# Attention with a mixture of experts: the residual's turns one batch later, and the halves of the value product in the other order

## The chip, the cores and the metric

One core of one Trainium2 chip runs the whole program. The time is device microseconds of one launch; a kernel's time is the median of several runs. Profiles are of one execution each.

## What the kernel computes

The input x has 16 batches of 112 rows of 256 floats. First every batch attends once to a context of 375 rows of its own (a bidirectional attention with a max over the context, layer norms ahead). Then four layers follow, and a last addition of the input. Cut to what matters, one layer is:

```python
h = _rms(x, ln1_w[l])                        
scores = einsum('bhqd,bhkd->bhqk', q, k) / sqrt(64) + causal_bias
out = einsum('bhqk,bhkd->bhqd', softmax(scores), v)
x = clip(x + out @ wo, -100, 100)            
h = _rms(x, ln2_w[l])
probs = softmax(h @ wr)                      
for e in range(8):
    o = o + comb[..., e:e + 1] * ((silu(h @ wg[e]) * (h @ wu[e])) @ wd[e])
x = clip(x + o, -100, 100)
```

All of it is in float32.

## The kernel before

The four layers follow one another, each with an attention stage (batch by batch) and an expert stage. In the expert stage rows are sorted by expert into 35 tiles of 128 rows, which lie in DRAM: GpSimd scatters the rows of x there by indirect DMAs (L673, `sorted_x`), and in the next layer's attention stage gathers the experts' outputs from there (L607, `y_in`). Attention stages stand at about 160 to 395, 635 to 870, 1110 to 1345 and 1590 to 1820 us of the span.

Each engine has its own program, with an order written out by hand, and the engines meet only at semaphores, which an instruction raises when it is done. A wait stands in an engine's queue: what is behind it waits too. In the attention stage all engines run a function `iteration(b)` for b = 0 to 15, in which they work on several batches at once:

- **TensorE**: the two halves of the scores of batch b (`scores`, L890 and L895); then queries and keys of the next pair of batches (`heads_of`, L865; two of the five groups in each batch, and the third one later in even batches); the routing logits of batch b-3 (`route_logits`, L939); the output projection of batch b-2 (`out_project`, L948); in odd batches the values of the next pair (`values`, L873); the turn of the residual's rows of batch b-2 (`turn_x`, L929: 112 x 256 rows transposed into two tiles, since logits need them turned); in odd batches the turn of the normed rows (L856); the value product of batch b-1 (`weigh`, L921).
- **ScalarE**: copies of the value product of batch b-2 (`copy_outputs`, L1329); the squares for the norm of a later batch (L1289); exponents in two halves of eight heads (`exponents`, L1314, an instruction for each head with the reading of its sum behind it); norm and the copy of the values (L1296, L1308) in odd batches; the scaling of the second eight heads (`scale_probs`, L1322); the copy of the turned rows of batch b-2 (`copy_out`, L1344, which also multiplies by the norm's weights); in odd batches the copy of the normed rows; the squares of batch b-2 (L1335).
- **VectorE**: the maxima of the two halves of scores (`maxima`, L1667); rotations of queries and keys (L1647 to L1651); the reciprocals and the scaling of the first eight heads (`sums`, L1676 to L1679); the logits' copy (L1709); the residual's addition and clip of batch b-2 (`add_attention`, L1700 and L1701, which raises the semaphore `d_wo`); the top two (L1715, L1717); transposes of the probabilities within blocks of 32 (L1694).
- **GpSimd**: the last addition of each rotation (L628), gathers (L607) and sums of the experts' outputs for later batches (L641 to L647), and near the end of the stage, in its iteration 13, 18 scatters (L673) in a row.

SP's queue carries the transfers that finish the transposes of the probabilities between blocks, and weights.

The value product of one batch is made in two halves of eight heads, p = 0 and p = 1, each of which writes a PSUM bank of its own (`weigh_bank`, banks 6 and 7). Both banks hold other things too: the outcome of the projection, which the residual's addition has to read before half p = 0 may write, and the turned rows, which ScalarE has to copy before half p = 1 may write. For that TensorE waits in `weigh(b-1)` for `d_wo` (the addition of batch b-2) ahead of half 0, and for `a_t2` (the copy of the turned rows of batch b-2) ahead of half 1. Ahead of the turn itself it waits for the same `d_wo`.

After the loop over the batches, what is left of the last batches (logits, projections and turns of batches 13 to 15) is interleaved with the first tiles of the experts. `RANK_STEP` (11) and `MID_STEP` (14) are the batches at whose end the rows of each expert are counted (`count_rows`), for the places in the sorted order.

Of the kernel before, what the change touches and what calls it, by code (L numbers as in the profile page):

```python
# [13 lines left out]
B, S, D = 16, 112, 256  # L14
# [35 lines left out]
SCALE = float(HD) ** -0.5  # L50


KB = 4
QB = 4
PAD = 32
KP = KB * PAD
BLOCKS = [(i, j) for i in range(QB) for j in range(i + 1)]
# [64 lines left out]
def xattn_ffn(nc, x, ctx_1024, w_sim, b_sim, W_qv, b_qv, ln1_w, ln2_w, wq, wk, wv, wo, wr, wg, wu, wd, const, out):  # L122
    with ExitStack() as stack:  # L123
# [645 lines left out]
        def _(pe):  # L769
# [129 lines left out]
            def layer(l, last_layer):  # L899

                def weigh(b):

                    pe.wait_ge(ld_pt, (l * B + b + 1) * 16 * len(BLOCKS))
                    pe.wait_ge(a_v, l * NP + b // 2 + 1)
                    if 0 < b < B - 1:
                        pe.wait_ge(d_wo, l * B + b)
                    if b == B - 1:
                        pe.wait_ge(m_xT, l * NT + 2)
                    for p in range(2):
                        if p and b:  # L910
                            pe.wait_ge(a_t2, l * B + min(b, B - 2))
                        for q0 in (0, 96):
                            for j in range(2):
                                unit = 2 * p + j
                                out = ps[64 * j:64 * j + 64, weigh_bank(b, p), 0:GN].rearrange("d (h q) -> d h q", h=4)
                                if q0 == 0:
                                    out = out[:, :, 0:96].rearrange("d h (i q) -> d i h q", i=3)
                                    moved = probT[0:S, 0:3, 4 * unit:4 * unit + 4, :]
                                else:
                                    out, moved = out[:, :, 96:S], probT[0:S, 3, 4 * unit:4 * unit + 4, 0:S - 96]  # L920
                                last = pe.matmul(out, v_s[:, b % 4, unit * HD:unit * HD + HD], moved, start=True, stop=True)  # L921
                        last.then_inc(p_ot, 1)

                def turn_x(b):

                    bank, c = turned_at(b)
                    pe.wait_ge(d_wo, l * B + b + 1)
                    for k in range(KD):
                        last = pe.transpose(ps[:, bank, c + k * S:c + k * S + S],  # L929
                                            x_sb[:, b, 0:D].rearrange("p (m k) -> p k m", k=KD)[:, k], ident[0:S, 0:S])  # L930
                    last.then_inc(p_t2, 1)
# [8 lines left out]
                                         start=(k == 0), stop=(k == KD - 1))  # L940
                    last.then_inc(p_lg, 1)

                def out_project(b, p):

                    pe.wait_ge(a_ot, l * 32 + 2 * b + p + 1)
                    bank, c = out_at(b)
                    for i in range(4):
                        last = pe.matmul(ps[0:S, bank, c:c + D], oT[:, p, i * S:i * S + S], wo_s[:, 4 * p + i, :],  # L948
                                         start=(p == 0 and i == 0), stop=(p == 1 and i == 3))
                    if p:  # L950
                        last.then_inc(p_wo, 1)

                def count_rows(h, bank):
# [87 lines left out]
                def iteration(b):  # L1041
# [13 lines left out]
                    else:  # L1055
                        pe.wait_ge(ld_wv, (l + 1) * 16)
                        values(l, 0, 7)

                    if more and not odd:
                        pe.wait_ge(a_t1, l * B + 2 * (g + 1) + 2)  # L1060
                        heads_of(l, g + 1, 0, 4)
                        pe.wait_ge(a_v, l * NP + g + 1)
                        heads_of(l, g + 1, 1, 5)
# [5 lines left out]
                    if b == 2:  # L1069
                        pe.wait_ge(ld_wo, (l + 1) * 16 * 4)  # L1070
                    if b > 2:
                        pe.wait_ge(a_ot, l * 32 + 2 * b - 3)
                        route_logits(b - 3)
                    if b > 1:
                        out_project(b - 2, 0)
# [7 lines left out]
                    if b == B - 1:  # L1083
                        for T in range(2):
                            turn_tile(T, T, 1, 5, T * KD * SLOT)
                    if b > 1:
                        turn_x(b - 2)
                    if odd and g + 2 < NP:

                        pe.wait_ge(d_rope, l * 40 + (g + 1) * LOADS + 5)  # L1090
# [53 lines left out]
                pe.wait_ge(m_xT, l * NT + 2)  # L1144
                up(0, 0, e0, wg_s, 0, m_g)
                up(0, 0, e0, wu_s, 1, m_u)
                pe.wait_ge(d_rt, l * NPART + 2)
                up(1, 1, e1, wg_s, 2, m_g)
                pe.wait_ge(a_ot, l * 32 + 2 * B - 3)
                route_logits(B - 3)  # L1150
                for p in range(2):
                    out_project(B - 2, p)
# [1 line left out]
                turn_hidden(0)  # L1154
                up(1, 1, e1, wu_s, 3, m_u)
                turn_x(B - 2)
                pe.wait_ge(a_ot, l * 32 + 2 * B - 1)
                turn_tile(2, 0, 2)
                route_logits(B - 2)
                for p in range(2):  # L1160
# [68 lines left out]
        def _(act):  # L1229
# [94 lines left out]

            def layer(l, last_layer):

                def copy_outputs(b, p):
                    act.wait_ge(p_ot, l * 32 + 2 * b + p + 1)
                    act.activation(oT[:, p, :], ps[:, weigh_bank(b, p), 0:GN], ACT.Copy).then_inc(a_ot, 1)  # L1329

                def square_out(b):
# [44 lines left out]
                def iteration(b):  # L1376
# [5 lines left out]
                        square_in(l, b + LEAD - 1)  # L1382
                    if b:
                        exponents(l, b, 0)
                        exponents(l, b, 1)
                    else:
                        copy_values(l, 0, 7)
# [2 lines left out]
                    if odd and g + 1 < NP:  # L1390
                        copy_values(l, g + 1, 5)
                    scale_probs(l, b)
                    if b > 1:
                        copy_out(b - 2)
                    if odd and g + 2 < NP:
                        for k in range(KD):
                            copy_in(l, g + 2, k, 4, k * TN)
# [54 lines left out]
                copy_outputs(B - 2, 1)  # L1452
                act.wait_ge(d_turn, l * 32 + 32)
                tanh(0, 0)
                tanh(1, 1)
                copy_outputs(B - 1, 0)
                copy_outputs(B - 1, 1)
# [700 lines left out]
```

## Time and profile before

| | us |
|---|---|
| median of 3 runs | 2060.88 |
| the three runs | 2065.01, 2060.88, 2052.08 |
| the profiled execution | 2062.53 |
| its span | 2060.7 |

Over the span TensorE is busy for 89%, VectorE for 65%, ScalarE for 47% and GpSimd for 33%, and the mean granted TensorE clock is 0.947 of the full one. The shares are means over stages of different kinds, so they don't say what bounds a stage. The profile lists instructions by engine, line, operation and tile with start and length; for an instruction that was preceded by idle time of its engine it names what ended that time: the instruction of another engine whose semaphore came last, or "remote" or "issue" where no instruction of the profile fits. TensorE's rows (PE) are matmuls; its loads of weights (PEld) overlap them.

### The profile page before, as it was taken

How to read it: one execution, taken by the hardware profiler on the slowest of the kernel's cores; microseconds unless marked ns; L12 is line 12 of the kernel's file. 1: busy time of each engine (PE TensorE's matmuls, PEld its weight loads, DVE VectorE, ACT ScalarE, POOL GpSimd, SP SyncE). 2: the span in 40 equal slices, each digit the busy share in tenths (PEclk: the TensorE clock that was granted, in tenths of full speed). 3: DMA queues.
4: the chain of work that ended last, by engine and by line, in shares of the span. 5: the costliest groups of instructions: out<-in, count | busy, mean ns of one | idle time of the engine just before them, and what ended most of it. 6: DMA issues, size and time to landing. Idle time of an engine off the chain costs nothing. (4 is left out here: it accounts for less than half of the span.)

```text
span 2060.7 us, 36686 instructions
## 1 busy us (share of the span) xinstructions
PE 1838.5 (89%) x10100; PEld 1333.5 (65%) x10101; DVE 1347.3 (65%) x3010; ACT 974.3 (47%) x3881; POOL 681.3 (33%) x888
## 2 busy tenths in 40 slices
PE   7998998699998999699998999599998989689995
PEld 5887786356666777455666777365666777455663
DVE  4768887454567888454566888555566888555556
ACT  5647775422226776432225777342234777442221
POOL 4742222330125552321034653412023654411014
PEclk9999998799999999699999999799999999889998
DMA  5424532345653531336563551335663552235665
GB/s 167 123 82 138 163 80 52 104 109 147 152 137 113 177 116 43 99 94 153 146 156 99 174 155 41 91 87 146 146 164 86 173 178 48 72 76 137 146 162 165
DMA packets 304449, 252.27 MB, mean 122 GB/s; under 512 B 156066, under 2 KB 275572, under 8 KB 304180
## 3 DMA queue, kind: packets, MB, share of 16 engines
q1 hardware_dynamic: 289960, 214.63, 39.3%
q0 software_dynamic: 13952, 35.33, 5.9%
q8 instruction: 78, 1.28, 0.3%
q14 instruction: 79, 0.65, 0.1%
q10 hardware_dynamic: 380, 0.38, 0.1%
HBM read 137.32 MB, written 73.05 MB: 102 GB/s over the span
## 5 line engine op out<-in xcount | busy, mean ns | idle before, releaser
L982 PE MATMUL ps<-arena,xeT 128*128 x1120 | 509.6, 595 | 2.4 <-ACT xeT L1357 2.4
L1314 ACT ACTIVATE parena<-ps,nmax 112x112 f32<-112x112 f32 x1024 | 345.5, 385 | 189.1 <-DVE nmax L1667 157.2
L982 PEld LDWEIGHTS ps<-arena,xeT 128*128 128x128 f32 x1120 | 211.4, 191 | 200.9 <-issue 194.9
L628 POOL TENSOR_TENSOR qk<-qk,rope 128x448 f32<-128x448 f32 x128 | 145.5, 1137 | 522.2 <-DVE rope L1651 522.2
L1367 ACT ACTIVATE parena<-ps,er 128x512 f32<-128x512 f32 x140 | 96.2, 687 | 416.2 <-PE ps L982 378.6
L948 PE MATMUL ps<-wo_s,oT 128*112 128x256 f32 x1024 | 251.8, 393 | 44.4 <-issue 44.1
L607 POOL DMA_INDIRECT y_in<-sorted_y,pos x114 | 111.1, 975 | 494.3 <-DMA sorted_y<-tarena 390.4
L865 PE MATMUL ps<-xnT,wqk_s 128*128 128x224 f32 x1280 | 266.1, 357 | 5.9 <-DVE qk L1661 3.3
L865 PEld LDWEIGHTS ps<-xnT,wqk_s 128*128 128x128 f32 x1280 | 236.0, 190 | 16.7 <-DVE qk L1661 4.3
L1314 ACT ACTIVATION_READ_ACCUMULATOR parena<-ps,nmax 112x1 f32 x1024 | 243.2, 237 | 0.0
L948 PEld LDWEIGHTS ps<-wo_s,oT 128*112 128x112 f32 x1024 | 180.5, 181 | 90.7 <-issue 56.6
L1667 DVE TENSOR_REDUCE nmax<-ps 112x8 f32<-112x896 f32 x128 | 135.0, 1077 | 151.7 <-remote 100.1
L1959 DVE SCALAR_TENSOR_TENSOR parena<-parena,ps 128x512 f32<-128x512 f32 x140 | 96.1, 686 | 190.1 <-ACT parena L1367 177.7
L673 POOL DMA_INDIRECT sorted_x<-x_sb,pos_x x128 | 121.7, 951 | 204.4 <-DVE pos_x L1892 168.3
L1322 ACT ACTIVATE parena<-parena,rrec 112x112 f32<-112x112 f32 x512 | 149.7, 376 | 79.6 <-DVE rrec L1676 79.4
L1357 ACT ACTIVATE xeT<-ps,ln2T 128x128 f32<-128x128 f32 x280 | 87.2, 364 | 173.0 <-PE ps L976 145.5
L1694 DVE STREAM_TRANSPOSE tarena<-parena 128x1024 f32<-128x1024 f32 x128 | 157.3, 1236 | 14.3 <-ACT parena L1322 10.5
L921 PE MATMUL ps<-probT,v_s 112*64 112x384 f32 (+1 forms) x1024 | 140.7, 407 | 23.2 <-ACT x2T L1344 23.2
L1961 DVE SCALAR_TENSOR_TENSOR parena<-parena,er,ps 128x512 f32<-128x512 f32 x140 | 104.6, 747 | 58.3 <-PE ps L982 47.3
L895 PE MATMUL ps<-qk 64*112 64x112 f32 x2048 | 137.3, 279 | 0.0
L1010 PE MATMUL ps<-arena,tarena 128*128 x512 | 127.1, 393 | 4.2 <-issue 4.2
L921 PEld LDWEIGHTS ps<-probT,v_s 112*64 112x64 f32 x1024 | 67.6, 150 | 95.8 <-issue 60.3
(214 smaller groups left out, 2871.9 us busy)
## 6 DMA issues: line engine op xcount, KB each, us to landing
probT<-tarena SPq DMA_DIRECT2D x576, 64.0 KB
sorted_y<-tarena SPq DMA_DIRECT2D x140, 128.0 KB
xe<-sorted_x SPq DMA_DIRECT2D x132, 130.0 KB
arena<-in_L_ffn_wg_dram SPq DMA_DIRECT2D x32, 512.0 KB, 3.9
arena<-in_L_ffn_wu_dram SPq DMA_DIRECT2D x32, 512.0 KB, 4.6
arena<-in_L_ffn_wd_dram SPq DMA_DIRECT2D x32, 512.0 KB, 5.7
hid_d<-tarena SPq DMA_DIRECT2D x240, 64.0 KB
tarena<-hid_d SPq DMA_DIRECT2D x60, 256.0 KB
```

The lines of the kernel that those rows point to most:

```text
L628: pool.tensor_tensor(q, q, rope[m % 2][:, :], ALU.add).then_inc(g_rope, 1)
L673: pool.indirect_dma_start(out=sorted_x if h == 0 else sorted_x[0:HROWS - WHOLE * SLOT, :], out_offset=bass.IndirectOffsetOnAxis(ap=pos_x[: ...
L865: last = pe.matmul(ps[:, bank, x * TN:x * TN + TN], wqk_s[:, k, n, :], xnT[:, g % 2, k, :], start=(k == 0), stop=(k == KD - 1))
L895: last = pe.matmul(out(j)[:, i, :], qT[g % 2][js, 4 * p + i, u * S:u * S + S], keys[g % 2][js, p, u * S:u * S + S], start=False, stop=(i = ...
L921: last = pe.matmul(out, v_s[:, b % 4, unit * HD:unit * HD + HD], moved, start=True, stop=True)
L948: last = pe.matmul(ps[0:S, bank, c:c + D], oT[:, p, i * S:i * S + S], wo_s[:, 4 * p + i, :], start=(p == 0 and i == 0), stop=(p == 1 and i ...
L982: last = pe.matmul(ps[:, bank, :], xeT[u][:, k, :], w[:, bass.ds(e * 1024 + k * 512, 512)], start=(k == 0), stop=(k == KD - 1))
L1010: last = pe.matmul(ps[:, 6, u * D:u * D + D], chunk, wd_s[:, bass.ds(e * 1024 + c * D, D)], start=(c == 0), stop=(c == 3))
L1314: last = act.activation(prob[0:S, n, 0:S], ps[0:S, bank, h * S:h * S + S], ACT.Exp, bias=nmax[:, b % 2, n:n + 1], scale=-1.0, accum_out=rs ...
L1322: last = act.activation(prob[0:S, n, 0:S], prob[0:S, n, 0:S], ACT.Copy, scale=rrec[:, n:n + 1])
L1667: dve.tensor_reduce(nmax[:, b % 2, hs].rearrange("p (n h) -> p n h", n=2), heads(b, p), AX_X, ALU.min).then_inc(d_max, 1)
L1694: dve.transpose(turned[:, 2 if p else b % 2, :, :, :], prob[:, hs, :].rearrange("q n (j k) -> q j n k", j=KB)).then_inc(d_turn, 1)
```

## The change

The value product makes its half p = 1 first and its half p = 0 second, and so do the projection, which adds up over both halves, and ScalarE's copies of them. The wait for `d_wo` now stands ahead of the second half made (p = 0) alone, the wait for `a_t2` ahead of the first one (p = 1), for the copy of one batch earlier. The turn of batch b-3's rows is made in iteration b right behind the scores; before, the turn of batch b-2 was made there ahead of the value product. It waits for ScalarE's copies of the value product of batch b-2. ScalarE copies the turned rows of batch b-3 between the two halves of exponents of batch b; before, it copied those of batch b-2 behind the scaling of the probabilities. The logits of batch b-3 stand where they stood, and so need a copy made in the same iteration. After the loop the turn and the copy of batch 13 stand among the first tiles of the experts. VectorE's and GpSimd's programs don't change.

```diff
+HALVES = (1, 0)
...
-                    if 0 < b < B - 1:
-                        pe.wait_ge(d_wo, l * B + b)
                     if b == B - 1:
                         pe.wait_ge(m_xT, l * NT + 2)
-                    for p in range(2):
-                        if p and b:
-                            pe.wait_ge(a_t2, l * B + min(b, B - 2))
+                    for p in HALVES:
+                        if p and b > 1:
+                            pe.wait_ge(a_t2, l * B + b - 1)
+                        if not p and 0 < b < B - 1:
+                            pe.wait_ge(d_wo, l * B + b)
...
-                def out_project(b, p):
-
-                    pe.wait_ge(a_ot, l * 32 + 2 * b + p + 1)
+                def out_project(b, n):
+
+                    p = HALVES[n]
+                    pe.wait_ge(a_ot, l * 32 + 2 * b + 2)
...
+                    if b > 2:
+                        pe.wait_ge(a_ot, l * 32 + 2 * b - 2)
+                        turn_x(b - 3)
                     if more and not odd:
                         pe.wait_ge(a_t1, l * B + 2 * (g + 1) + 2)
                         heads_of(l, g + 1, 0, 4)
...
                     if b > 2:
-                        pe.wait_ge(a_ot, l * 32 + 2 * b - 3)
                         route_logits(b - 3)
...
-                    if b > 1:
-                        turn_x(b - 2)
...
                 up(0, 0, e0, wu_s, 1, m_u)
+                pe.wait_ge(a_ot, l * 32 + 2 * B - 2)
+                turn_x(B - 3)
                 pe.wait_ge(d_rt, l * NPART + 2)
                 up(1, 1, e1, wg_s, 2, m_g)
-                pe.wait_ge(a_ot, l * 32 + 2 * B - 3)
                 route_logits(B - 3)
...
-                def copy_outputs(b, p):
-                    act.wait_ge(p_ot, l * 32 + 2 * b + p + 1)
+                def copy_outputs(b, n):
+                    p = HALVES[n]
+                    act.wait_ge(p_ot, l * 32 + 2 * b + n + 1)
...
                         exponents(l, b, 0)
+                        if b > 2:
+                            copy_out(b - 3)
                         exponents(l, b, 1)
...
                     scale_probs(l, b)
-                    if b > 1:
-                        copy_out(b - 2)
...
                 tanh(0, 0)
+                copy_out(B - 3)
                 tanh(1, 1)
```

## Rows read from the trace of the kernel before

**Rows 1.** Windows of 25 us: busy us (instructions) by engine, clock, DMA share, GB/s.

```profile
700.00:725.00 25.00, 21.78 (x182) 17.59 (x181) 20.58 (x41) 18.19 (x79) 13.08 (x16) 1.00 0.53 172
950.00:975.00 25.00, 25.00 (x83) 15.14 (x83) 11.76 (x22) 6.27 (x15) 0.00 (x0) 1.00 0.60 142
```

**Rows 2.** Waits, whole span: engine, tile, line, releaser; us, times, longest.

```profile
PE ps L929 <- DVE x_sb L1701: 63.2, 55, 8.8
```

**Rows 3.** The line of VectorE's maxima (L1667): what ended its idle time.

```profile
  remote: 100.1, 16
```

**Rows 4.** Timeline of TensorE, batches 5 and 6 of layer 1: start, us, instruction, idle before.

```profile
697.69 0.47 PE L939 MATMUL ps<-wr_s,x2T 128*112 128x8 f32 x4
698.01 3.69 PE L948 MATMUL ps<-wo_s,oT 128*112 128x256 f32 x16
701.53 1.89 PE L873 MATMUL ps<-wv_s,xnT 128*112 128x256 f32 x8
704.52 0.49 PE L929 MATMUL ps<-cst,x_sb 112*128 112x112 f32 x2 [1.09 <-DVE x_sb L1701]
...
706.82 0.98 PE L921 MATMUL ps<-probT,v_s 112*64 112x384 f32 x8 [0.43 <-ACT x2T L1344]
...
708.96 0.96 PE L895 MATMUL ps<-qk 64*112 64x112 f32 x16
...
720.01 0.49 PE L929 MATMUL ps<-cst,x_sb 112*128 112x112 f32 x2 [1.50 <-DVE x_sb L1701]
```

**Rows 5.** Timeline of VectorE, the same stretch.

```profile
694.90 2.04 DVE L1667 TENSOR_REDUCE nmax<-ps 112x8 f32<-112x896 f32 x2
...
699.05 2.16 DVE L1679 TENSOR_TENSOR parena<-parena,rrec 112x896 f32<-112x896 f32 x1
...
708.98 1.09 DVE L1667 TENSOR_REDUCE nmax<-ps 112x8 f32<-112x896 f32 x1 [1.42 <-PE ps L895]
712.08 1.09 DVE L1667 TENSOR_REDUCE nmax<-ps 112x8 f32<-112x896 f32 x1 [2.00 <-remote]
...
715.59 1.09 DVE L1679 TENSOR_TENSOR parena<-parena,rrec 112x896 f32<-112x896 f32 x1
...
724.97 2.04 DVE L1667 TENSOR_REDUCE nmax<-ps 112x8 f32<-112x896 f32 x2
```

**Rows 6.** Timeline of ScalarE, the same stretch.

```profile
690.90 0.57 ACT L1344 ACTIVATE x2T<-ps,ln2T 128x112 f32<-128x112 f32 x2
...
698.30 0.39 ACT L1314 ACTIVATE parena<-ps,nmax 112x112 f32<-112x112 f32 x1
...
703.96 2.34 ACT L1322 ACTIVATE parena<-parena,rrec 112x112 f32<-112x112 f32 x8
```

**Rows 7.** Timeline of GpSimd, the same stretch.

```profile
699.13 1.12 POOL L628 TENSOR_TENSOR qk<-qk,rope 128x448 f32<-128x448 f32 x1
...
708.76 1.05 POOL L607 DMA_INDIRECT y_in<-sorted_y,pos  x1 [0.35 <-issue]
```

**Rows 8.** VectorE's maxima of batch 14 of layer 1, both halves.

```profile
845.15 1.09 DVE L1667 TENSOR_REDUCE nmax<-ps 112x8 f32<-112x896 f32 x1 [10.94 <-remote]
857.33 1.09 DVE L1667 TENSOR_REDUCE nmax<-ps 112x8 f32<-112x896 f32 x1 [10.55 <-remote]
```

**Rows 9.** GpSimd's scatters of layer 1, the first and the last of 18.

```profile
831.37 1.05 POOL L673 DMA_INDIRECT sorted_x<-x_sb,pos_x  x1 [0.17 <-issue]
...
852.67 0.94 POOL L673 DMA_INDIRECT sorted_x<-x_sb,pos_x  x1 [0.30 <-issue]
```

**Rows 10.** ScalarE's copy of a value product during these scatters.

```profile
835.29 0.54 ACT L1329 ACTIVATE oT<-ps 128x448 f32<-128x448 f32 x1 [0.95 <-issue]
```

**Rows 11.** TensorE during and after these scatters.

```profile
831.98 3.25 PE L921 MATMUL ps<-probT,v_s 112*64 112x384 f32 x16
...
837.16 0.96 PE L895 MATMUL ps<-qk 64*112 64x112 f32 x16
...
862.33 0.65 PE L929 MATMUL ps<-cst,x_sb 112*128 112x112 f32 x2 [4.20 <-DVE x_sb L1701]
```

More of the change, by code:

```diff
@@ L948, in out_project @@
                         last = pe.matmul(ps[0:S, bank, c:c + D], oT[:, p, i * S:i * S + S], wo_s[:, 4 * p + i, :],
-                                         start=(p == 0 and i == 0), stop=(p == 1 and i == 3))
-                    if p:
+                                         start=(n == 0 and i == 0), stop=(n == 1 and i == 3))
+                    if n:
                         last.then_inc(p_wo, 1)
@@ L1156, in layer @@
                 turn_x(B - 2)
-                pe.wait_ge(a_ot, l * 32 + 2 * B - 1)
+                pe.wait_ge(a_ot, l * 32 + 2 * B)
                 turn_tile(2, 0, 2)
```

## The prediction

> **What bounds the kernel now.** I began with the windows of 25 us [rows 1]. In the expert stage TensorE is busy for the whole 25.00 us, so nothing that leaves its work alone can help there. In the attention stage it is busy for 21.78 and VectorE for 20.58: both are nearly full, and either can be the next limit once the other is relieved. So the change can only win in the four attention stages and in what follows them until the experts run.
>
> Next I read who waited for whom [rows 2]. TensorE stands 63.2 us, 55 times, ahead of the residual's turn (L929), for VectorE's clip. That is the wait that the change goes at. VectorE has its own: its score maxima (L1667) waited 100.1 us in 16 cases for a signal that arrived long after the work it stands for [rows 3].
>
> Then the timelines of two batches of layer 1, batch 5 (odd) and batch 6 (even) [rows 4 to 7]. TensorE stands 1.09 us ahead of the turn and 0.43 ahead of the second half of the value product in batch 5, and 1.50 ahead of the turn in batch 6 [rows 4]: 3.0 us of a pair. VectorE starts its maxima at 694.90, 708.98 and 724.97 [rows 5]: the pair takes 30.07 us, 14.08 for the odd batch and 15.99 for the even one. The reader should see that VectorE idles 1.42 us only ahead of the even batch; at 694.90 and 724.97 it comes straight from other work, so there it is the limit and TensorE's waits cost nothing.
>
> The even batch has a second idle of 2.00 us [rows 5]: the scores ended at 708.96 + 0.96 = 709.92 by TensorE's rows, but VectorE was let go at 712.08. GpSimd was issuing an indirect gather from 708.76 [rows 7]. The other eight such cases come below.
>
> **Removed.** Once turns are a batch later, neither the turn nor the copy of the turned rows holds TensorE at the end of a batch. The half of the value product that writes bank 7 runs first (0.98 us [rows 4]); only the other half still waits for the residual's add. The clip that ended 1.09 or 1.50 us after TensorE was ready now comes 0 to 0.5 us after that first half. TensorE saves about 2.6 of the 3.0 us a pair. The number of turns, copies, matmuls and signals stays as it was; no DMA is moved, and SP's and GpSimd's queues keep their order. The turn itself (0.49 us) moves ahead of the heads.
>
> **Added.** The routing logits of batch b-3 now need a copy that ScalarE makes between its two halves of exponents. Queued behind that wait on TensorE are the output projection, the values and the value product; ScalarE, VectorE's add and VectorE's next batch wait for those. In batch 5, with M = 694.90 the start of the maxima, the first half of the exponents is through at 698.63 (its last pair of rows starts at 698.30, and pairs follow by 0.33), which is M + 3.73; the copy takes 0.57 [rows 6], so the logits can start at M + 4.35. They started at 697.69, M + 2.79. From there to the end of the values are 703.42 - 697.69 = 5.73 us [rows 4], to M + 10.1. The values' copy took 0.54 up to the start of the scaling, the scaling 2.34 [rows 6], and from its end at 706.30 to VectorE being free at 708.98 - 1.42 = 707.56 are 1.26. Sum: 4.35 + 5.73 + 0.54 + 2.34 + 1.26 = 14.22, where it was 14.08. **So the odd batch gains nothing**: the wait for the clip is replaced by a chain of exponents, copy, logits, projection, values and scaling of the same length. For the price of this chain the ends are -0.2 (exponents as they are, copy hidden) and +0.6 us (the whole copy late); I take +0.14, as summed.
>
> The even batch has no values to wait for, and there VectorE is the limit. Its own work is 15.99 - 2.00 = 13.99. Its maxima no longer stand ready for TensorE's last score: the second half of the scores ends about half a microsecond after M, under the first maximum, so the late signal may no longer be waited for. Against it the turn (0.49) and its wait for the outputs' copies (about 0.4, an estimate) stand ahead of the heads that VectorE needs next. I take 0.9 given back: 14.9. The ends are 14.0 (no cost, no late signal) and 16.0 (the signal as late as now). The pair is then 29.1, or 30.2 if the signal stays late.
>
> Over the program the 16 late cases were 100.1 us [rows 3]. Eight lie around the first burst of scatters of each layer, and I come to them now; two of these are in [rows 8] with 10.94 and 10.55, and the eight together are 86 us. The other eight are 14 us. Saving 1.1 of each 2.0 gives **-8 us**, with ends 0 and -14; layer 0 and the batches after the last gather I put at 0, since their odd batch exchanges one chain for the other.
>
> **The end of attention** holds more. In layer 1 GpSimd issues 18 scatters from 831.37 to 852.67 + 0.94 = 853.61 [rows 9]. The value product up to 835.23 was taken by ScalarE at once (835.29) [rows 10, 11]: 3.9 us into the burst signals are still prompt. The scores of batch 14 followed, ending at 838.12, 6.8 us into it [rows 11], and VectorE saw their halves at 845.15 and 857.33 [rows 8], the second 3.7 us after the last scatter. Then exponents, add and clip followed, and TensorE turned at 862.33 [rows 11].
>
> With the change the turn (0.65) and half of the value product (3.25 / 2 = 1.6) leave the place ahead of these scores, so they end 2.2 us earlier, 4.5 us into the burst: between a prompt row (3.9) and a late one (6.8). If they get through, exponents and sums of batch 14 run under the burst. What is left after it are add and clip (0.8), half a value product (1.6) and the ranks' count (0.8; the two 0.8 are estimates from the same stretch): the next scores start at 857.3 + 0.8 + 1.6 + 0.8 = 860.5, where they started at 862.33 + 0.65 + 3.25 + 0.8 = 867.0 [rows 11], so -6.5. About 1.1 of it I give back for batch 15, where no heads cover the logits' new wait, and for a second burst: -5.4. If they stay held, so is the turn's signal behind them; the logits and the projection, which ran during the burst until now, start only at 858.0. In [rows 4] they take 0.32 + 3.69 = 4.0 us; the value product took 3.25 in this stretch against 2 x 0.98 there, 1.66 times as long, so I put them at 6.6. Then add and clip and half a product end at 858.0 + 6.6 + 0.8 + 1.6 = 867.0, where the whole product ended at 862.33 + 0.65 + 3.25 = 866.2: +0.8, and with the same 1.1 +1.9. Between -5.4 and +1.9 a layer no row decides, since the new time lies between the prompt and the late row. I take two layers of four at each: 2 x (-5.4) + 2 x 1.9 = **-7 us**.
>
> **Sum.** The profiled execution took 2062.53 us, its span 2060.7; the median of the three runs is 2060.88, 1.65 less. 2062.5 - 8 - 7 = 2047.5, so 2046 against the median.
>
> **A rule that could speak against it.** VectorE's scaling of the first half of the probabilities takes 1.09 us in the even batch and 2.16 in the odd one, where GpSimd's add of 1.12 starts 0.08 us after it [rows 5, 7]. The Trainium skill (SBUF — State Buffer, Who interferes with whom) says that a VectorE instruction with two operands in SBUF and a GpSimd instruction that reads SBUF share a port, so that one blocks the other wholly. The trace agrees. By that rule a shift that brought an add under the even batch's scaling too would cost 1.07 us a pair, some 24 us over 22 pairs, and give 2070; I think it unlikely, since both engines keep their orders and the add waits for a rotation that VectorE issues after the scaling.
>
> **The rivals.**
> - *All four layers let the scores through.* 4 x (-5.4) - 8 = -29.6: 2031. For it: signals were prompt 3.9 us into the burst, and fewer instructions are now queued behind the scores. Against it: the scores were the first thing held.
> - *The burst holds everything, the late signal within the batches goes.* 4 x 1.9 - 8 = -0.4: 2060, no change to be seen. The change not doing what it says falls here as well: the second half still waits for the same clip, and where the clip is over 1 us late nothing is saved.
> - *Slower: the logits' wait becomes the bound.* The late signal stays (0), the burst holds (+7.6), and the odd chain takes the copy's upper end, 0.6 us for each of some 24 odd batches (+14.4): 2083, or 2072 at the summed 0.14. It decides as soon as ScalarE's copy ends later than M + 4.2 in an odd batch. For it: the copy sits behind exponents that can't start before VectorE's maximum. Against it: the even batches have room for it.
>
> **How the numbers follow.** Forecast 0.42 (2046, itself 2034 to 2058), all four 0.20, no change 0.20, slower 0.18. A difference under 1% (20.6 us of 2060.88, so below 2040.3 or above 2081.5) can't be told from no change here. Faster by more: the 0.20 and a third of the forecast, 0.35. Slower by more: most of the last rival's upper half and mishaps, 0.15. The rest 0.50. The range leaves out 1 in 10 at each end: below all four layers with the full 14 us, 2024, and above the middle of the slow rival, 2076.
>
> **What would show it.** Right: no wait for the clip ahead of L929; TensorE waiting for ScalarE ahead of L939, 1 to 2.5 us in odd batches and little in even ones; VectorE's late signal gone in the even batches and the pair near 29.1; in the burst VectorE's maxima of batch 14 soon after its start in some layers. Wrong: a pair at 30 or more with the late signal still there, VectorE waiting for the projection (L948), or the second maxima of batch 14 still 3.7 us after the last scatter in all layers. What I see least is why signals are late under GpSimd's indirect DMAs; if it hangs on something that the new order moves, the time can leave the range at either end.

## The result: 1.4% slower, and the profile after

The changed kernel takes 2089.53 us (median of 10 runs, 2079.53 to 2096.39), the kernel before 2059.98 (10 runs): ratio 1.0137, 95% interval 1.0107 to 1.0166. The forecast was 2046, its range ended at 2076. The profiled execution of the changed kernel took 2082.91 us, its span is 2081.1 where it was 2060.7.

**What the change was made for did happen.** The waits over the whole span (us, times, longest), answering to [rows 2, 3], and a line of the groups of instructions (busy us, mean ns of one | idle before):

```profile
PE ps L940 <- ACT x2T L1348: 143.0, 43, 18.7
DVE nmax L1672 <- remote: 61.8, 5, 19.5
PE ps L930 <- ACT oT L1333: 9.4, 16, 0.6
...
L950 PE MATMUL ps<-wo_s,oT 128*112 128x256 f32 x1024 | 286.2, 442 | 0.0
```

No wait for the clip is left ahead of the turn (now L930); the 63.2 us of before are gone. VectorE's maxima wait 5 times for a late signal, not 16 times, and all 5 are around the scatters. In their place stands what is now the largest wait of TensorE: the logits (L940) wait 143.0 us for ScalarE's copy of the turned rows. And the projection (L950), whose matmuls did not change in number or size, takes 286.2 us where it took 251.8 (page of before, L948).

**Where the time went.** I cut each layer by the starts of VectorE's maxima. Of layer 1 of the changed kernel these are, with the two scalings of one pair of batches (L1684):

```profile
633.16 2.04 DVE L1672 TENSOR_REDUCE nmax<-ps 112x8 f32<-112x896 f32 x2
...
689.34 2.04 DVE L1672 TENSOR_REDUCE nmax<-ps 112x8 f32<-112x896 f32 x2
...
693.49 2.16 DVE L1684 TENSOR_TENSOR parena<-parena,rrec 112x896 f32<-112x896 f32 x1
...
705.33 2.19 DVE L1672 TENSOR_REDUCE nmax<-ps 112x8 f32<-112x896 f32 x2
...
710.84 1.09 DVE L1684 TENSOR_TENSOR parena<-parena,rrec 112x896 f32<-112x896 f32 x1
...
720.22 2.04 DVE L1672 TENSOR_REDUCE nmax<-ps 112x8 f32<-112x896 f32 x2
...
813.50 2.09 DVE L1672 TENSOR_REDUCE nmax<-ps 112x8 f32<-112x896 f32 x2
...
850.60 1.09 DVE L1672 TENSOR_REDUCE nmax<-ps 112x8 f32<-112x896 f32 x1 [19.49 <-remote]
...
866.94 1.09 DVE L1672 TENSOR_REDUCE nmax<-ps 112x8 f32<-112x896 f32 x1 [0.16 <-PE ps L896]
...
1096.09 1.08 DVE L1672 TENSOR_REDUCE nmax<-ps 112x8 f32<-112x896 f32 x1
```

Batch 1 starts at 633.16, batch 13 at 813.50: stretch A, 180.3 us. From there to the second maxima of batch 15 at 866.94: stretch B, 53.4. From there to the first maxima of the next layer at 1096.09 (in the last layer to the end of the span): stretch C, 229.2. Added over the four layers, from one profile of each kernel:

| kernel | A: batches 1 to 13 | B: 13 to 15 | C: the rest |
|---|---|---|---|
| before | 727.9 | 203.8 | 914.5 |
| changed | 719.5 | 210.0 | 934.2 |
| difference | -8.4 | +6.2 | +19.7 |

The remaining 2.9 us lie ahead of batch 1, mostly in the first 143 us, where nothing was changed; other kernels with the same code there start between 140.5 and 143.8. So the batches gave in sum the 8 us forecast for them, but not where it was forecast: by layer A changed by -5.1, -5.8, +1.7 and +0.7 us. The ends of the stages lost 25.9 us where 7 were forecast as a gain.

**The new wait and what follows it.** TensorE in the batches of [rows 4]:

```profile
693.76 0.56 PE L940 MATMUL ps<-wr_s,x2T 128*112 128x8 f32 x4 [2.00 <-ACT x2T L1348]
694.18 5.37 PE L950 MATMUL ps<-wo_s,oT 128*112 128x256 f32 x16
...
709.79 0.56 PE L940 MATMUL ps<-wr_s,x2T 128*112 128x8 f32 x4
710.20 3.69 PE L950 MATMUL ps<-wo_s,oT 128*112 128x256 f32 x16
...
724.63 0.56 PE L940 MATMUL ps<-wr_s,x2T 128*112 128x8 f32 x4 [1.97 <-ACT x2T L1348]
725.05 5.37 PE L950 MATMUL ps<-wo_s,oT 128*112 128x256 f32 x16
```

In the odd batch TensorE idles 2.00 us ahead of the logits, and the same 16 matmuls take 5.37 us; in the even batch it doesn't idle, and they take 3.69. The windows of these stretches (us, busy us of PE, PEld, DVE, ACT, POOL, then the granted clock, DMA share, GB/s) say why:

```profile
691.80:693.80 2.00, 0.04 (x1) 0.04 (x1) 1.72 (x5) 2.00 (x13) 1.84 (x4) 1.00 0.69 211
693.80:696.80 3.00, 3.00 (x12) 2.32 (x13) 2.81 (x4) 3.00 (x18) 0.90 (x1) 0.66 0.44 102
696.80:699.40 2.60, 2.60 (x11) 2.00 (x10) 0.87 (x3) 0.39 (x1) 1.77 (x2) 0.73 0.91 265
...
710.20:713.70 3.50, 3.50 (x18) 2.92 (x18) 3.28 (x7) 2.23 (x14) 0.00 (x0) 1.00 0.53 101
```

Behind the idle stretch the granted clock is 0.66 and 0.73, a part of the time at the lower level of 1.2 GHz; in the even batch it is 1.00. The Trainium skill (TensorE: Matmul & The Clock Gate, HAM oscillation — how this bites in real kernels) tells of a kernel in which a wait for a DMA between bursts of matmuls sends the clock to its lower level, so that the next burst starts there. The trace agrees in that, with 0.66 behind the wait and 1.00 without one. The waits of that example are longer than the 2.00 us here, though, and here the shorter one was followed by the drop as well.

**The end of layer 1**, TensorE first, then GpSimd's first and last scatter, answering to [rows 9, 11] (VectorE's maxima of batch 14, [rows 8], are the 850.60 above):

```profile
829.80 1.10 PE L896 MATMUL ps<-qk 64*112 64x112 f32 x11
...
833.46 0.43 PE L896 MATMUL ps<-qk 64*112 64x112 f32 x2 [0.47 <-issue]
...
836.31 0.35 PE L930 MATMUL ps<-cst,x_sb 112*128 112x112 f32 x1 [0.39 <-issue]
855.06 0.92 PE L940 MATMUL ps<-wr_s,x2T 128*112 128x8 f32 x4 [18.41 <-ACT x2T L1348]
855.83 5.05 PE L950 MATMUL ps<-wo_s,oT 128*112 128x256 f32 x16
...
870.16 0.91 PE L940 MATMUL ps<-wr_s,x2T 128*112 128x8 f32 x4 [2.83 <-ACT x2T L1348]
870.92 6.03 PE L950 MATMUL ps<-wo_s,oT 128*112 128x256 f32 x16
```

```profile
824.80 1.05 POOL L674 DMA_INDIRECT sorted_x<-x_sb,pos_x  x1 [0.17 <-issue]
...
846.11 0.94 POOL L674 DMA_INDIRECT sorted_x<-x_sb,pos_x  x1 [0.30 <-issue]
```

By TensorE's rows the scores' first half was done at 829.77 (its last group started at 828.81 and took 0.96), 5.0 us into the scatters, and VectorE saw it at 850.60, 3.5 us after the last one. TensorE, which before worked off logits and projection in that time, stood idle for 18.41 us, since both need a copy that stands behind exponents of the held scores. After it both projections run in part at the lower clock: they take 5.05 and 6.03 us, at a granted clock of 0.72 from 855.80 to 860.90 and 0.61 from 870.90 to 877.00.

### The profile page after: what moved, and what is told of

Its sections match the earlier page's. It is cut to its first block, busy times and chain, and to the rows that moved or that the text cites. A ratio compares the mean times of both kernels' runs of the same rounds, so it can differ in the third digit from the quotient of the medians.

```text
span 2081.1 us, 36742 instructions
## 1 busy us (share of the span) xinstructions
PE 1827.0 (88%) x10100; PEld 1331.4 (64%) x10101; DVE 1333.8 (64%) x3010; ACT 971.0 (47%) x3881; POOL 679.6 (33%) x888
## 4 chain that ended last, share of the span: by engine, by line
PE 56%; DVE 18%; ACT 11%; issue 7%; another core or an unknown queue 4%; DMA 2%; POOL 1%; SPq 1%; DVEq 0%; POOLq 0%; ACTq 0%
PE ps L984 20%; PE ps L1012 11%; PE ps L950 10%; ACT parena L1317 5%; PE ps L866 3%; DVE tarena L1699 3%; DVE rope L1652 2%; DVE rope L1656 2%; PE ps L874 2%; ACT parena L1325 2%; DVE nmax L1672 2%; PE ps L848 2%; PE ps L940 1%; PE ps L978 1%
## 5 line engine op out<-in xcount | busy, mean ns | idle before, releaser
L984 PEld LDWEIGHTS ps<-arena,xeT 128*128 128x128 f32 x1120 | 210.2, 190 | 197.4 <-issue 191.6
L950 PE MATMUL ps<-wo_s,oT 128*112 128x256 f32 x1024 | 286.2, 442 | 0.0
L1317 ACT ACTIVATION_READ_ACCUMULATOR parena<-ps,nmax 112x1 f32 x1024 | 253.0, 247 | 0.0
L950 PEld LDWEIGHTS ps<-wo_s,oT 128*112 128x112 f32 x1024 | 209.5, 210 | 53.0
L940 PE MATMUL ps<-wr_s,x2T 128*112 128x8 f32 x256 | 39.3, 262 | 144.5 <-ACT x2T L1348 143.0
L940 PEld LDWEIGHTS ps<-wr_s,x2T 128*112 128x112 f32 x256 | 34.8, 199 | 167.1 <-ACT x2T L1348 163.1
L896 PE MATMUL ps<-qk 64*112 64x112 f32 x2048 | 128.1, 261 | 8.5 <-issue 8.3
```

The lines of the kernel that those rows point to most:

```text
L896: last = pe.matmul(out(j)[:, i, :], qT[g % 2][js, 4 * p + i, u * S:u * S + S], keys[g % 2][js, p, u * S:u * S + S], start=False, stop=(i = ...
L984: last = pe.matmul(ps[:, bank, :], xeT[u][:, k, :], w[:, bass.ds(e * 1024 + k * 512, 512)], start=(k == 0), stop=(k == KD - 1))
L1317: last = act.activation(prob[0:S, n, 0:S], ps[0:S, bank, h * S:h * S + S], ACT.Exp, bias=nmax[:, b % 2, n:n + 1], scale=-1.0, accum_out=rs ...
```

## Experiments

All times are medians, ratios against the kernel before on the same chip. A, B and C are the stretches of the table above, from the profile of each run.

| run | us | ratio (95%) | A | B | C |
|---|---|---|---|---|---|
| e1, old order from batch 13 on | 2072.22 | 1.0066 (1.0040 to 1.0092) | 726.9 | 210.2 | 914.6 |
| e2, new order from there only | 2081.34 | 1.0099 (1.0075 to 1.0123) | 732.9 | 203.2 | 942.1 |
| e3, copy ahead of the exponents | 2008.42 | 0.9747 (0.9725 to 0.9770) | 674.1 | 198.1 | 919.9 |
| e4, halves not swapped | 2078.69 | 1.0093 (1.0072 to 1.0114) | 718.9 | 208.2 | 934.7 |
| e5, e3 and batch 13 as before | 2013.08 | 0.9768 (0.9743 to 0.9793) | 671.1 | 196.7 | 923.5 |
| e6, e3 and halves not swapped | 2022.89 | 0.9829 (0.9804 to 0.9854) | 685.2 | 202.8 | 918.6 |
| e7, copy behind the exponents | 2265.46 | 1.1001 (1.0970 to 1.1032) | 876.2 | 230.4 | 940.5 |
| e8, 24 small matmuls in the wait | 2111.82 | 1.0258 (1.0238 to 1.0278) | 762.2 | 206.8 | 926.0 |
| e9, 9 small matmuls in the wait | 2054.36 | 0.9991 (0.9973 to 1.0010) | 707.5 | 203.2 | 922.0 |
| e10, changed, scatters spread | 2038.27 | 0.9904 (0.9885 to 0.9923) | 730.9 | 158.0 | 937.2 |
| e11, before, scatters spread | 2015.10 | 0.9791 (0.9768 to 0.9813) | 725.7 | 155.3 | 923.1 |
| e12, e3, scatters spread | 1949.90 | 0.9484 (0.9459 to 0.9508) | 674.1 | 129.5 | 927.0 |

### e1 and e2: the end apart from the batches

```diff
+def later(t):
+
+    return t < 11
...
-                    if b > 2:
+                    if b > 2 and later(b - 3):
                         pe.wait_ge(a_ot, l * 32 + 2 * b - 2)
                         turn_x(b - 3)
...
+                    if b > 1 and not later(b - 2):
+                        turn_x(b - 2)
```

ScalarE's copies and the order of the halves go by the same `later`; in e2 it is `t > 10`.

> Batches up to the turn of batch 10 in the changed order, from iteration 13 on (turn and copy of batch 11 at its end) the order of before. Theory A, the loss arises at the end of each attention stage, where the scatters hold TensorE's signals and the logits now need a copy that stands behind exponents: the stretch from the maxima of batch 13 to the next layer falls back from 278, 283, 282, 301 us to about 277, 275, 274, 293, the batches before keep their gain of 8 us over the program, and the time is about 2052. Theory B, the loss is spread over all batches (the logits' wait, a lower clock after it): the end gains nothing, or less than 8 us in all, and the time stays at 2080 to 2090.

> The opposite: the order of before up to iteration 12, the changed order from the turn of batch 11 on. Theory A: the end costs what it cost in the changed kernel, some 26 us over the four layers, without the 8 us gained ahead of it: 2086 by the profile, up to 2097 against the median. Theory B: within 8 us of before, 2060 to 2068.

Both point to the end, and neither gives the sizes of theory A. With the old order at the end C is 914.6, as before (914.5); with the new order there alone it is 942.1. So C is the end's. But e1 came to 2072, not 2052: B kept its loss (210.2), and A was 726.9. The loss in B goes with iteration 13, whose logits still need the new copy in e1: in layer 1 they wait 5.14 us there and the projection behind takes 6.34, and in e2, where they don't need it, B is 203.2. Up to batch 12 e1 has the code of the changed kernel, whose own profile gave 719.5 (and e10, the same code again, 730.9). e2 ran from 2072.55 to 2097.67, and its profile is of the slowest of these executions, so its 942.1 may be high.

e2 also shows what a prompt signal would have been worth at the end. VectorE's maxima of batch 14 of layer 1 in e2 (batch 13 at 825.23, the last scatter from 857.87 to 858.81):

```profile
841.03 1.09 DVE L1691 TENSOR_REDUCE nmax<-ps 112x8 f32<-112x896 f32 x1 [1.65 <-PE ps L905]
862.60 1.09 DVE L1691 TENSOR_REDUCE nmax<-ps 112x8 f32<-112x896 f32 x1 [19.94 <-remote]
```

The first half of the scores gets through, and in the other layers too; the second is held until 3.8 us after the last scatter, and batch 15 starts 49.3 to 49.7 us after batch 13, where it was 49.0 to 49.2 before.

Part of what differs between the A's of the changed kernel, e1 and e10 is how often the projection is slow, which costs 1.7 us each time. In the odd batches 3 to 11 of the four layers (20 projections) over 5 us were taken by 10 in the changed kernel, 11 in e1, 14 in e10. That leaves 5 to 6 us of the differences open. The slow projections made the clock the next question.

### e3 and e7: the copy's place

```diff
+                        if b > 2 and later(b - 3):
+                            copy_out(b - 3)
                         exponents(l, b, 0)
-                        if b > 2:
-                            copy_out(b - 3)
                         exponents(l, b, 1)
```

`later` is true for every batch from here on, but for e5 and e11. In e7 the same two lines stand behind `exponents(l, b, 1)`.

> The changed kernel with ScalarE's copy of the turned rows ahead of both halves of exponents, not between them. Theory A: in layers 1 and 2 the logits of batch 11, which ended 42.5 us after the maxima of batch 13, end at about 39, since they no longer wait for exponents that wait for held scores; the stretch from there shortens by about 3.5 us in each of the two, 7 in all; in the other batches the odd ones lose their wait for the copy and the exponents start up to 0.6 us later: between -10 and +10. 2083 against 2089. Rival: the exponents are what each batch hangs on, then 0.6 us for each of 52 batches, +31: 2113.

> The changed kernel with the copy behind both halves of exponents. Theory: each batch is a chain from the maxima over the exponents ahead of the copy, the copy, logits, projection, heads or values and value product to the next scores; eight more exponents of 0.33 us make it 2.6 us longer, in 48 batches 127 us, and TensorE's longer idle ahead of the logits lowers its clock in all of them, up to 1.7 us more each: 2210 to 2300. Rival: the copy's place matters only at the end of the stages, then no more than 2.6 us three times a layer, 31: 2120.

e3 is 81 us faster than the changed kernel and 2.5% faster than the one before. I had expected 6, from the end alone: most of the gain is in the batches (A from 719.5 to 674.1, 45.4 us), and B and C fell by 26.2 us together. TensorE, then VectorE's maxima in e3:

```profile
692.69 0.47 PE L949 MATMUL ps<-wr_s,x2T 128*112 128x8 f32 x4
693.01 3.69 PE L959 MATMUL ps<-wo_s,oT 128*112 128x256 f32 x16
...
705.31 0.47 PE L949 MATMUL ps<-wr_s,x2T 128*112 128x8 f32 x4
705.63 3.69 PE L959 MATMUL ps<-wo_s,oT 128*112 128x256 f32 x16
```

```profile
688.98 2.05 DVE L1691 TENSOR_REDUCE nmax<-ps 112x8 f32<-112x896 f32 x2
...
703.51 2.04 DVE L1691 TENSOR_REDUCE nmax<-ps 112x8 f32<-112x896 f32 x2
...
715.88 2.05 DVE L1691 TENSOR_REDUCE nmax<-ps 112x8 f32<-112x896 f32 x2
```

The logits start without a wait, the projection is at 3.69 in both, and a pair of batches takes 715.88 - 688.98 = 26.9 us, where it took 30.07 before. The maxima have no idle time ahead of them: VectorE comes to them straight from other work. Over the pair it is busy for 25.22 of the 26.90 us, TensorE for 26.17, so both are now close to full.

e7 confirms the chain from the other side. Eight exponents more ahead of the copy cost 876.2 - 719.5 = 156.7 us. Of the batches in A, 3 to 12 need a copy, 40 over the four layers, so that is 3.9 each: 2.6 of exponents, and the other 1.3 is what the projections take longer (29 of these 40 took over 5 us, against 10 in the changed kernel). Two of them in layer 1:

```profile
759.36 0.60 PE L949 MATMUL ps<-wr_s,x2T 128*112 128x8 f32 x4 [3.72 <-ACT x2T L1364]
759.81 5.33 PE L959 MATMUL ps<-wo_s,oT 128*112 128x256 f32 x16
...
794.64 0.91 PE L949 MATMUL ps<-wr_s,x2T 128*112 128x8 f32 x4 [3.73 <-ACT x2T L1364]
795.41 6.29 PE L959 MATMUL ps<-wo_s,oT 128*112 128x256 f32 x16
```

The batch between them idles 2.80 us and its projection takes 3.69.

### e4 and e6: the halves

```diff
-HALVES = (1, 0)
...
+def halves(b):
+
+    return (0, 1)
```

> The changed kernel with the halves of the value product in the old order (0, 1): turn and copy late, swap undone. If the swap is what removes TensorE's stall for the clip, about 1 us of each odd batch and up to 1.5 of each even one come back where TensorE is on the path: batches 1 to 13 of the four layers take 728 to 740 us in all instead of 719.5, 2095 to 2105. If the later turn alone does it, 719 and 2089.

> The copy ahead of both halves of exponents, the halves of the value product in their old order. If the swap removes the stall for the clip, as the prediction had it, 1.0 to 1.5 us come back in each of 48 batches: 2055 to 2080. If the earlier turn and copy alone relieve TensorE, and VectorE sets the pace of 26.9 us a pair, the stall falls beside it: 2008 to 2015.

In the changed kernel the swap brings nothing: A is 718.9 without it and 719.5 with it, and the whole is rather faster without it (the intervals 1.0072 to 1.0114 and 1.0107 to 1.0166 just touch; 7 slow projections in those 20 batches of the profile against 10). In e3, where TensorE no longer waits for the copy, it is worth 14.5 us (2022.89 against 2008.42, on two chips; 17 by the ratios), with A at 685.2 instead of 674.1. The wait of the value product (L931) for the clip shows it, in e6 and then in e3:

```profile
PE ps L931 <- DVE x_sb L1725: 34.6, 44, 3.5
```

```profile
PE ps L931 <- DVE x_sb L1725: 3.4, 4, 1.0
```

A stall counts only when nothing longer stands beside it. Both expectations for "the swap carries the gain" were too high, and 2022.89 is past the 2008 to 2015 of the other.

### e5: the last turn in its old place

As e1 on top of e3, with `t < 13`.

> The copy ahead of both halves of exponents, and only the turn and copy of batch 13 in their old place, in iteration 15. Theory: the rest of the changed order's loss lies behind the maxima of batch 15, where the copy of batch 13 waits between the experts' first tiles: the four stretches from there to the next layer fall from 919.9 us in all to the 914.6 of before, the time from 2008 to about 2003. Rival: what is left of the loss comes from the turn of batch 12 and its logits, which stay late: 2008, no difference.

No difference that can be told (2013.08 against 2008.42, intervals overlap; C 923.5 against 919.9): the rival holds, and what C still loses in e3 doesn't hang on the place of batch 13's turn.

### e8 and e9: the clock by itself

```diff
                     if b > 2:
...
+                        if odd:
+                            for _ in range(9):
+                                pe.matmul(ps[0:S, 6, 456:512], ident[0:S, 0:S], ident[0:S, 0:56], start=True, stop=True)
                         route_logits(b - 3)
```

> The changed kernel, in odd batches with 24 small matmuls (56 columns, their result unused) on TensorE ahead of the wait for the copy, where it stands idle for some 2.0 us. Theory: that idle time lowers TensorE's clock and so makes the projection behind it 5.37 us long where it took 3.69; with the small matmuls in it the clock stays at the upper level, TensorE's time in the projections falls from 286 to 250 to 265 us, the odd batches of 16.0 us become 14.3 to 14.6, and the time falls by 10 to 20 us, to about 2072. Rival: the projections are slow for another reason (the reads of the weights, GpSimd's gathers beside them): they stay at 5.37, and the small matmuls cost up to 0.5 us in each odd batch: 2089 to 2102.

> As the run with 24 small matmuls, with 9 of them: 48 rows took 4.84 us there, so 18 take 1.8, within the idle time of 2.0 us. Theory (idle time lowers the clock): projections at 3.69 as there (247 us in all, against 286), odd batches 14.3 to 14.6 and no longer 16.0, the batches 1 to 13 of the four layers 700 to 710 us where the changed kernel has 719.5 in its profile; 2065 to 2080. Rival: with shorter work ahead the clock falls all the same: projections 5.37, 2089.

e8 has 24 of these matmuls in place of 9; nothing reads their result, and each shows as two rows. Nothing that the kernel needs is done earlier in e9: the copy, the wait for it and all orders are those of the changed kernel; TensorE only isn't idle in the wait. It takes 2054.36 us, 35 less than the changed kernel (30 by the ratios, since the chips differ), and can't be told from the kernel before. In layer 1:

```profile
689.36 1.89 PE L1090 MATMUL ps<-cst 112*112 112x56 f32 x18
691.51 0.56 PE L949 MATMUL ps<-wr_s,x2T 128*112 128x8 f32 x4 [0.26 <-ACT x2T L1367]
691.92 3.69 PE L959 MATMUL ps<-wo_s,oT 128*112 128x256 f32 x16
...
L959 PE MATMUL ps<-wo_s,oT 128*112 128x256 f32 x1024 | 258.0, 409 | 0.0
```

The projection is at 3.69 in all batches from 3 to 12 of every layer, and 258.0 us in all against 286.2. By stretches e9 takes back 12.0 us in A, 6.8 in B and 12.2 in C. The time lies below the 2065 to 2080 expected, and behind batch 12 some projections stay slow (6.13 and 6.46 us in iterations 13 and 14 of layer 1). The rival, another reason for slow projections such as the gathers beside them, is out for batches 3 to 12. e8 showed the same of the projections (247 us in all, 3.69 in batches 3 to 12), but its 24 matmuls took 4.84 us in a wait of 2.0, so its time rose: there the theory's expectation of the time missed, and that of the clock held.

### e10 to e12: the scatters spread

```diff
+                held = (None, (p_sc, l * 32 + 29), (p_sc, l * 32 + 30), (p_lg, l * B + 12), (p_wo, l * B + 13),
+                        (p_ot, l * 32 + 27), (p_ot, l * 32 + 28), (p_sc, l * 32 + 31), (p_sc, l * 32 + 32))
                 for b in range(a, z):
+                    if held[b]:
+                        pool.wait_ge(*held[b])
+                        alone(pool)
                     scatter(0, b)
```

`held` names what each pair of scatters waits for: the first pair goes at once, and each later one waits for the next of eight signals of TensorE.

> The changed kernel with its 18 scatters let go batch by batch: after the first two, each pair waits for the next of eight signals of TensorE (scores of batch 14, logits, projection, value product, scores of batch 15). Theory: scatters in a row hold TensorE's signals until 3.7 us after the last, and what the changed order loses behind the maxima of batch 13 is that its logits and projection wait for a held signal. Spread, the signals come within 2 us each, the maxima of batch 15 start some 32 to 38 us after those of batch 13 where it was 50 to 52, and the excess of 26 us over the kernel before from the maxima of batch 13 on goes below 10 against the kernel before with the same spread. Time 2035 to 2060. Rival: signals are held whenever any scatter is under way, so pairs hold as long as a row does: maxima of batch 15 at 45 to 52 us, 2080 to 2100.

> The kernel before with the same spread of the scatters. Theory: maxima of batch 15 at 32 to 38 us after those of batch 13 instead of 49; the first tiles of the experts then wait for the last scatters, so a gain of 5 to 10 us a layer: 2020 to 2040. Rival: 2060 or more, since signals are held as before and the scatters end later.

> The changed kernel with the copy ahead of both halves of exponents, and the same spread. Theory: the 45 us that the copy's place gained in the batches and the 5 to 10 us a layer of the spread add up: 1970 to 1990. Rival: with the scores of batch 14 already ahead of most of the scatters there is less to free: 2000 to 2010.

Spread, the signals are let through: B falls by 48 to 69 us in all three. The maxima of batches 14 and 15 of layer 1 in e12 (batch 13 at 777.25), and GpSimd's first, third and last scatter:

```profile
791.34 1.09 DVE L1696 TENSOR_REDUCE nmax<-ps 112x8 f32<-112x896 f32 x1
793.00 1.09 DVE L1696 TENSOR_REDUCE nmax<-ps 112x8 f32<-112x896 f32 x1
...
805.35 1.09 DVE L1696 TENSOR_REDUCE nmax<-ps 112x8 f32<-112x896 f32 x1 [0.72 <-DVE route L1787]
807.73 1.09 DVE L1696 TENSOR_REDUCE nmax<-ps 112x8 f32<-112x896 f32 x1 [1.29 <-PE ps L910]
```

```profile
788.56 1.05 POOL L683 DMA_INDIRECT sorted_x<-x_sb,pos_x  x1 [0.18 <-issue]
...
792.14 0.95 POOL L683 DMA_INDIRECT sorted_x<-x_sb,pos_x  x1 [1.27 <-PE ps L910]
...
813.60 1.59 POOL L683 DMA_INDIRECT sorted_x<-x_sb,pos_x  x1 [0.30 <-issue]
```

Batch 15 starts 28.1 us after batch 13, where it was 49. But theory A of the end fell: I expected the excess of the changed order behind batch 13 to go below 10 us once signals are prompt, and it is (158.0 + 937.2) - (155.3 + 923.1) = 16.8, of 25.9. So in these profiles held signals are about a third of it; by the medians 23.2 of the 29.5 us between the two orders stay. What stays has the form of the batches' loss: in layer 1 of e10 TensorE idles 3.82 and 5.74 us ahead of the logits of iterations 14 and 15, and the projections behind take 6.39 and 5.99, where that of iteration 14 takes 3.69 in e11. That it is all of the rest was not shown. e12 puts the copy ahead of the exponents and spreads the scatters: 1949.90 us, 5.2% below the kernel before and the fastest here. e11 (2015.10) and e12 came out below the 2020 to 2040 and 1970 to 1990 expected.

## Why the prediction was wrong

**Right: the wait for the clip goes, and the late signals of the even batches with it.** [rows 2] has no successor, the "remote" cases of [rows 3] fell from 16 to 5. The even batch was put at 14.9 us and took 14.89 in this pair (705.33 to 720.22). The whole pair took 30.88, though, where it was 30.07 before and 29.1 in the forecast.

**Failed: "For the price of this chain the ends are -0.2 ... and +0.6 us ...; I take +0.14, as summed."** The chain itself was read correctly: the copy starts at M + 3.73 as forecast (693.07, M = 689.34). But its terms were taken from [rows 4], where TensorE had been busy up to the logits and the projection ran at the full clock. I left out what the new wait does to the engine that waits: 2.00 us idle, granted clock 0.66, projection 5.37 for 3.69. The odd batch took 15.99 (689.34 to 705.33), which is the 14.22 of the sum, 1.68 for the projection and 0.1 more. Where the clock held, odd batches took 14.3 (batches 5, 7 and 9 of layer 0, batch 9 of layer 1). The odd batch grew by 1.9 us, three times the +0.6 of the worst end. e9 measures this term over the whole kernel: 2089.53 - 2054.36 = 35 us, or 30 by the ratios, as much as the 29.5 that the change lost; 28.2 of it is time of the projections. Even without it the change gains nothing that can be told, so this step alone doesn't account for the 14 us of gain forecast.

**Right in sum, in part by luck: -8 us in the batches.** The profile shows -8.4, but -5.1 of it came in layer 0, which the forecast put at 0, while layers 2 and 3, where a gain was forecast, lost (+1.7 and +0.7). With the other profiles of the same code, A is 719.5, 726.9 and 730.9 in the changed order and 727.9, 732.9 and 725.7 (e2, e11) in the old: 3 us apart in the mean. So the gain is small, and varies with the number of slow projections.

**Failed: "I take two layers of four at each: 2 x (-5.4) + 2 x 1.9 = -7 us" for the end.** No layer got its scores through early. The first half of the scores of batch 14 was seen 27.5, 37.1, 37.3 and 31.4 us after the maxima of batch 13 in the four layers, against 20.0, 25.1, 20.1 and 24.4 before. A prompt first half would not have brought the -5.4 either: in e2 and e3 it came 14.9 to 17.3 us after the maxima of batch 13, the second half only after 29.0 to 37.5, and batch 15 started after 45.2 to 49.9, against 49.0 to 49.2. And the held case was priced at +1.9 a layer; B and C lost 25.9 us in all, 6.5 a layer. The forecast had logits and projection start 4.4 us after the last scatter (858.0 against 853.61), as if the turn alone had to come through. In layer 1 they started 8.0 us after it (855.06 against 847.05), since the copy stands behind the exponents of the held scores; they took 5.8 us where 6.6 were put. And iteration 13 was left out: its logits wait 5.1 to 5.4 us for the copy in all four layers, and the projections behind take 6.2 to 6.7. In iteration 15 these are 2.8 and 5.1 to 6.1 us, where 1.1 were given back.

**The rivals.** "The logits' wait becomes the bound" came nearest, with 0.18: the copy was late and the burst held. Its third condition, that the late signal stays, did not hold, and it stopped at 2083 because it carried only the copy's 0.6 us and +1.9 a layer for the burst. The rule of the Trainium skill on the shared port (SBUF — State Buffer, Who interferes with whom) brought no 24 us: the scalings stayed at 2.16 in the odd batch and 1.09 in the even one.

**Also not foreseen: the swap of the halves**, part of the 2.6 us a pair that TensorE was to save, is worth nothing here (e4) and 14.5 us where the chain is gone (e6 against e3).

## What to carry to other kernels

Price a new wait on TensorE with two terms, the time it waits and what the matmuls behind it take at the lower clock; here the second alone was as large as the loss. When a step is moved ahead of work that needs it, move its producer on the other engine as far ahead as its input allows: between the exponents the same copy cost 81 us against the place ahead of them. And look at the waiting engine's next-best limit before crediting a removed stall: the 26.9 us a pair, with VectorE and TensorE both close to full, were within reach only once both the stall and the chain were gone.

## What the runs showed of the hardware

- Behind an idle stretch of 2.00 us the granted clock was 0.66 over the next 3.00 us, but not behind every such stretch: of the 20 odd batches 3 to 11 of the changed kernel, 10 had the slow projection, and three with 1.99 to 2.01 us idle kept 3.69. In layer 0, where that idle time was 1.4 us in four of the five, only the one with 1.61 had it. What decides in between was not found.
- Signals of TensorE were held while GpSimd issued indirect scatters in a row, in layer 1 until 3.5 us past the last one (850.60 against 847.05), and TensorE's own instructions came singly (0.7 to 2.1 us apart from 832 to 836). Spread by waits, the same 18 scatters let the scores' signals of batch 14 through. What resource it is stays open.
